# Two attention networks on 128 graphs: masks added by GpSimd in SBUF, the maxima moved behind the aggregate's statistics

**Trace summary.** One profiled execution on the slowest core, in us unless ns is written; L12 is line 12 of the kernel. 1 busy time (PEld: TensorE's weight loads), 2 busy tenths in 40 slices (PEclk: granted clock), 3 DMA queues, 4 the chain that ended last, 5 costly groups with the idle time before them and its releaser, 6 DMA issues.

```text
span 2465.8 us, 48330 instructions
## 1 busy us (share of the span) xinstructions
PE 2400.0 (97%) x16104; PEld 1695.9 (69%) x16104; DVE 2013.9 (82%) x7199; ACT 2025.9 (82%) x4205; POOL 1674.1 (68%) x1610
## 2 busy tenths in 40 slices
PE   5999999999999999999999999999999999999995
PEld 3666767777677767777677776777767776677764
DVE  6777888788878888878887789878888878888867
ACT  4868788888887888788888788878897879887876
POOL 3546676668776787666866678766785768765774
PEclk9999999999999999999999999999999999999997
DMA  6111221113211232112311132212221113211211
GB/s 194 27 35 40 69 56 23 39 44 82 57 39 23 53 86 52 31 39 57 82 35 40 31 78 69 40 27 57 68 67 25 39 44 82 57 35 27 50 43 63
DMA packets 299385, 129.89 MB, mean 53 GB/s; under 512 B 211072, under 2 KB 297856, under 8 KB 299136
## 3 DMA queue, kind: packets, MB, share of 16 engines
q1 hardware_dynamic: 294640, 122.21, 21.0%
q10 hardware_dynamic: 4496, 4.60, 0.6%
HBM read 59.66 MB, written 16.78 MB: 31 GB/s over the span
## 4 chain that ended last, share of the span: by engine, by line
PE 82%; DVE 6%; ACT 6%; POOL 4%; issue 1%; DMA 0%; ACTq 0%; DVEq 0%; POOLq 0%; SPq 0%
PE psY L558 35%; PE psH L542 30%; PE psG L521 6%; PE psG L542 4%; PE psT L515 2%; PE psT L508 2%; PE psG L623 1%; PE psT L623 1%; ACT psH L753 1%; PE psT L510 1%; ACT ghi L753 1%; ACT rr L731 1%; ACT xs L731 1%; POOL rb L1325 1%; POOL xs L1300 1%
## 5 line engine op out<-in xcount | busy, mean ns | idle before, releaser
L558 PE MATMUL psY<-w2h,ghi 128*128 128x256 f16 x3072 | 838.0, 273 | 8.3 <-DVE rr L953 4.4
L558 PE MATMUL psY<-w2l,ghi 128*128 128x256 f16 x3072 | 837.9, 273 | 0.0
L558 PE MATMUL psY<-w2h,glo 128*128 128x256 f16 x3072 | 837.9, 273 | 0.0
L753 ACT ACTIVATE ghi<-psH,b1col 128x512 f16<-128x512 f32 x672 | 463.9, 690 | 312.4 <-PE psH L542 308.8
L943 DVE TENSOR_TENSOR glo<-psH,ghi 128x512 f16<-128x512 f32 x672 | 458.6, 684 | 253.7 <-ACT psH L753 253.6
L542 PE MATMUL psH<-hth,w1h 128*128 128x512 f16 x1344 | 510.4, 380 | 6.1 <-DMA htl<-nhl 5.9
L542 PE MATMUL psH<-htl,w1h 128*128 128x512 f16 x1344 | 510.3, 380 | 0.0
L542 PE MATMUL psH<-hth,w1l 128*128 128x512 f16 x1344 | 510.1, 380 | 0.0
L753 ACT ACTIVATE psH<-psH,b1col 128x512 f32<-128x512 f32 x672 | 444.9, 662 | 0.0
L558 PEld LDWEIGHTS psY<-w2h,ghi 128*128 128x128 f16 x3072 | 300.7, 98 | 105.0 <-DVE glo L943 8.2
L558 PEld LDWEIGHTS psY<-w2l,ghi 128*128 128x128 f16 x3072 | 300.8, 98 | 94.4
(11 more groups left out here) (190 smaller groups left out, 4716.5 us busy)
## 6 DMA issues: line engine op xcount, KB each, us to landing
x<-in_x_dram SPq DMA_DIRECT2D x32, 512.0 KB, 4.9
out_dram<-ob SPq DMA_DIRECT2D x30, 512.0 KB, 2.9
xin<-in_x_dram SPq DMA_DIRECT2D x28, 512.0 KB, 3.6
adj<-in_adj_dram SPq DMA_DIRECT2D x31, 256.0 KB, 3.3
adjin<-in_adj_dram SPq DMA_DIRECT2D x30, 256.0 KB, 4.0
xs<-in_x_dram SPq DMA_DIRECT2D x4, 512.0 KB, 10.5
x<-in_L_gnn_W_dram SPq DMA_DIRECT2D x4, 512.0 KB, 7.4
hth<-nhl SPq DMA_TRANSPOSE x96, 3.2
```

The lines of the kernel that those rows point to most:

```text
L558: last = pe.matmul(psY[b // 2][:, b % 2 * D:(b % 2 + 1) * D], g[:, c, b * P:(b + 1) * P], w[:, l, c, :], start=(c == 0 and n == 0 and b % ...
L753: last = act.activation(dst, bank[:], ACT.Gelu, bias=b1col[:, layer(k), m:m + 1], scale=1.0 / WSCALE)
```

**Old kernel.**

| what | before |
|---|---|
| median of 3 runs | 2466.08 us (2465.97 to 2467.18) |
| the profiled execution | 2467.64 us, its span 2465.8 us |
| granted TensorE clock, mean | 0.991 of full speed |
| PE busy | 2400.0 us, 97% |
| VectorE, ScalarE, GpSimd busy | 2013.9, 2025.9, 1674.1 us (82%, 82%, 68%) |
| chain that ended last, by engine | PE 82%, DVE 6%, ACT 6%, POOL 4% |
| a GpSimd operation on 128x1024 (L1325) | 2364 ns, 96 times |
| TensorE's idle time until DVE rr L953, glo L943, pts L1109 | 4.4, 2.8, 5.2 us in all |

**Computes.**

```python
mask = adjacency_matrix + eye(n) > 0                    # first network, three layers
scores = si[:, :, None] + sj[:, None, :] + attn_b[l]
scores = where(scores >= 0, scores, 0.2 * scores)
attn = softmax(where(mask, scores, -inf))
h = layernorm(x + einsum('bij,bjd->bid', attn, x), g1[l], beta1[l])
ff = gelu(h @ W1[l] + b1[l]) @ W2[l] + b2[l]
x = layernorm(h + ff, g2[l], beta2[l])

e = leaky_relu(f1 + f2.T, 0.2)                          # second network, one layer
attn = softmax(where(adj == 0, -1e9, e))
x = x + elu(attn @ relu(layernorm(x)))
```

**Modification.** The mask product goes out of both calls of `score_rows` inside the loop (the drain at the end keeps it). The masks, which were 1 where there is no edge, are now held as -2^100 there and 0 elsewhere, which takes the first network's mask a second VectorE operation in each group. GpSimd adds them to `rl` and `lrl` after ScalarE wrote these, and VectorE waits for that sum. VectorE's maximum of the second network moves from step 0, ahead of `gelu_parts(it, k, 0)`, to step 2, behind the statistics of the aggregate and `gelu_parts(it, k, 1)`; that of the first network moves behind `residual`.

```diff
--- before.py
+++ after.py
@@ -308,6 +308,9 @@
         sj_ps = sem("sj_ps")
         kcol_ok = sem("kcol_ok")
         kink_ok = sem("kink_ok")
+        mask_raw = sem("mask_raw")
+        row_ok = sem("row_ok")
+        l_row = sem("l_row")
         max_ok = sem("max_ok")
         probs = sem("probs")
         pt_ps = sem("pt_ps")
@@ -505,10 +508,13 @@
             def score_rows(cols, mask, done, bank=psT):
 
                 for b in range(GB):
-                    pe.matmul(bank[:, b * P:(b + 1) * P], cols[:, b:b + 1].broadcast_to((P, P)), ident[:],
-                              start=(b == 0), stop=False, is_transpose=True, skip_group_check=True)
-                pe.matmul(bank[:], big_eye[:], mask[:].rearrange("p b j -> p (b j)"), start=False, stop=True,
-                          skip_group_check=True).then_inc(done, 1)
+                    last = pe.matmul(bank[:, b * P:(b + 1) * P], cols[:, b:b + 1].broadcast_to((P, P)), ident[:],
+                                     start=(b == 0), stop=(mask is None and b == GB - 1), is_transpose=True,
+                                     skip_group_check=True)
+                if mask is not None:
+                    last = pe.matmul(bank[:], big_eye[:], mask[:].rearrange("p b j -> p (b j)"), start=False, stop=True,
+                                     skip_group_check=True)
+                last.then_inc(done, 1)
 
             def turn_probs(src, done, bank=psT):
                 for b in range(GB):
@@ -583,8 +589,7 @@
                         if has(it, k + 1):
                             pe.wait_ge(pt_ok, stage(it, k + 1, 1, 1))
                         pe.wait_ge(l_cols, group(it, q, 2, 1))
-                        pe.wait_ge(mask1_ok, group(it, q, 1, 1))
-                        score_rows(lscol, mask1, l_sj)
+                        score_rows(lscol, None, l_sj)
                     if step == 0 and phase == 0 and has_group(it, q - 1):
                         pe.wait_ge(l_probs, group(it, q - 1, 1, 1))
                         if has(it, k + 1):
@@ -607,10 +612,8 @@
                             pe.wait_ge(l_max, group(it, q, 1, 1))
                         if phase == 0 and has_group(it, q - 1):
                             pe.wait_ge(l_pt_ok, group(it, q - 1, 1, 1))
-                        if layer(k + 2) == 0:
-                            pe.wait_ge(mask0_ok, group(it, (k + 2) // PER * SLOTS + (k + 2) % PER, 1, 1))
                         pe.wait_ge(score_cols, stage(it, k + 2, 2, 1))
-                        score_rows(scol[(k + 2) % SLOTS], mask0[(k + 2) % SLOTS], sj_ps)
+                        score_rows(scol[(k + 2) % SLOTS], None, sj_ps)
                     if step in (3, 5) and phase == 0 and has_group(it, q - 1):
                         half = int(step == 5)
                         if half == 0:
@@ -1030,10 +1033,10 @@
                         else:
                             dve.wait_ge(adj_in, landed(it, g))
                         dve.tensor_tensor(mask0[g % SLOTS][:], first_adj[g] if first(it, k + 2) else adjin[:], neg_eye[:].rearrange("p (a j) -> p a j", a=1)
-                                          .broadcast_to((P, GB, P)), ALU.is_le).then_inc(mask0_ok, 1)
-                    if step == 0 and l1 and phase == 2:
-                        dve.wait_ge(l_kink, group(it, q, 1, 1))
-                        scores_and_max(lrl, lv, lnmax).then_inc(l_max, 1)
+                                          .broadcast_to((P, GB, P)), ALU.is_le).then_inc(mask_raw, 1)
+                        dve.wait_ge(mask_raw, group(it, g, 1, 1))
+                        dve.tensor_scalar(mask0[g % SLOTS][:], mask0[g % SLOTS][:], -BIG, None,
+                                          ALU.mult).then_inc(mask0_ok, 1)
                     if step == 1 and has(it, k + 1):
                         for b in range(GB):
                             if b % 2 == 0:
@@ -1044,13 +1047,16 @@
                         mean_var(st1, mv1).then_inc(y_ok, 1)
                     if step == 1 and l1 and phase == 1:
                         second_half(it, k, q, 0)
+                    if step == 2 and l1 and phase == 2:
+                        dve.wait_ge(l_row, group(it, q, 1, 1))
+                        scores_and_max(lrl, lv, lnmax).then_inc(l_max, 1)
+                    if step == 2 and has(it, k - 1):
+                        residual(it, k - 1)
                     if step == 2 and has(it, k + 2):
-                        dve.wait_ge(kink_ok, stage(it, k + 2, 1, 1))
+                        dve.wait_ge(row_ok, stage(it, k + 2, 1, 1))
                         scores_and_max(rl, vv, nmax).then_inc(max_ok, 1)
                         if first(it, k) and k == -2:
                             low_w1(0)
-                    if step == 2 and has(it, k - 1):
-                        residual(it, k - 1)
                     if step == 2 and has(it, k + 1):
                         if has(it, k):
                             dve.wait_ge(rb_ok, stage(it, k, 2, 1))
@@ -1099,7 +1105,10 @@
                     if step == 3 and l1 and phase == 1:
                         second_half(it, k, q, 1)
                         dve.wait_ge(adj1_in, group(it, q, 16, 16))
-                        dve.tensor_scalar(mask1[:], adj1[:], 0.0, None, ALU.is_equal).then_inc(mask1_ok, 1)
+                        if at_end(it, k):
+                            dve.tensor_scalar(mask1[:], adj1[:], 0.0, None, ALU.is_equal).then_inc(mask1_ok, 1)
+                        else:
+                            dve.tensor_scalar(mask1[:], adj1[:], 0.0, -BIG, ALU.is_equal, ALU.mult).then_inc(mask1_ok, 1)
                     if step == 7 and has(it, k + 2):
                         dve.wait_ge(probs, stage(it, k + 2, 1, 1))
                         dve.wait_ge(pt_ps, stage(it, k + 2, 1, 1))
@@ -1283,6 +1292,10 @@
                     pool.wait_ge(x_ok, stage(it, k - 2, 2, 1))
                     pool.wait_ge(x1_ok, group(it, (k - 2) // PER * SLOTS + s, 1, 1))
                     pool.tensor_tensor(x1[s][:], x1[s][:], rr[:], ALU.add).then_inc(x_ok, 1)
+                if l1 and phase == 2:
+                    pool.wait_ge(l_kink, group(it, q, 1, 1))
+                    pool.wait_ge(mask1_ok, group(it, q, 1, 1))
+                    pool.tensor_tensor(lrl[:], lrl[:], mask1[:], ALU.add).then_inc(l_row, 1)
                 if has(it, k + 1):
                     pool.wait_ge(probs, stage(it, k + 1, 1, 1))
                     apart(pool)
@@ -1294,6 +1307,11 @@
                     pool.tensor_tensor(ln1[:, 0, :], mv1[:, :, 1], eps_sq[:], ALU.add).then_inc(ln1_small, 1)
                     pool.wait_ge(ln1_small, stage(it, k + 1, 2, 1))
                     pool.tensor_tensor(ln1[:, 1, :], ln1[:, 0, :], mhalf[:], ALU.pow).then_inc(ln1_small, 1)
+                if has(it, k + 2):
+                    pool.wait_ge(kink_ok, stage(it, k + 2, 1, 1))
+                    if layer(k + 2) == 0:
+                        pool.wait_ge(mask0_ok, group(it, (k + 2) // PER * SLOTS + (k + 2) % PER, 1, 1))
+                    pool.tensor_tensor(rl[:], rl[:], mask0[(k + 2) % SLOTS][:], ALU.add).then_inc(row_ok, 1)
                 if has(it, k - 2) and layer(k - 2) < L - 1:
                     s = (k - 2) % SLOTS
                     pool.wait_ge(x_ok, stage(it, k - 2, 2, 1))
```

**Forecast.** The prediction took TensorE, busy 97% of the span, to bound the loop: 2466 - 27 (mask products) + 56 (phase 2 bank waits) + 13 (phase 0 bank waits) = 2508 us, range 2480 to 2535 us.

**Outcome.** The kernel now needs 6.9% more time.

The median rose from 2466.02 us (now of four runs) to 2635.18 us (2632.35 to 2639.75 in four runs), a ratio of 1.0688 (95% interval 1.0673 to 1.0703). The profiled execution took 2634.31 us, with a span of 2632.5 us and a mean granted clock of 0.987. The predicted 2508 us and its range of 2480 to 2535 us were far too low; the direction was right.

What follows compares the result with a forecast made beforehand.

Steps and rivals of the forecast that it cites:

- The mask products are worth 27 us on TensorE: In the loop, 96 + 28 mask products leave TensorE, each saving the 0.22 us between starts: 27 us gained.
- In phase 2 TensorE waits 2.0 us for the bank in each of 28 windows, 56 us: In phase 2, TensorE waits for psT until the second network's later maximum has read it: mean 2.0 us, 56 us lost.
- In phase 0 it waits 0.45 us, 13 us: In phase 0, TensorE waits for psT until the first network's maximum, behind GpSimd's sum: 0.45 us in 28 windows, 13 us.
- The later exponentials stay within the slack of the activations: Exponentials behind the later maxima should stay within the activations' slack; no cost was put on this in the sum.
- Each wait costs its own length: In the sum, TensorE's waits for psT counted at their length, 56 and 13 us, with nothing behind TensorE giving phase 2's back.

**Why the prediction was wrong: the slack behind the exponentials was not there.**

**The main cause.** VectorE's first-network maximum came later in each window, and the work behind it had no slack for that: maximum, exponentials, high and low half of the normalised rows, then the subtraction that gives `glo`, for which TensorE waits. In the changed kernel ScalarE stood 186.8 us before the table load of the exponentials until that maximum was there (1.4 us before), and TensorE waited 62.8 us for `glo` (2.8 us before), beside 79.0 us for the PSUM bank `psT` that both networks' scores share. (`glo` is the low f16 half of the feed-forward block's hidden values.) Both halves of the change are each enough: without any mask in the loop, the new places of the maxima alone took 2686.25 us against 2444.41; with GpSimd's sums and both maxima at the old places the kernel took 2637.93 us, and with everything 2635.18 us. With the sums alone it was mostly the residual, which stands behind the maximum there, that came late: TensorE waited 97.8 us for it. The costs overlap and do not add, so taking back one move gained at most 18.6 us.

How little slack there was stands in the trace of the kernel before, in the phase 1 window in which the changed kernel then waited 2.54 us for `glo`:

```profile
1290.87 0.60 PE L508 MATMUL psT<-ident,scol 128*128 128x128 f32 x4
...
1293.05 0.29 DVE L933 CUSTOM_DVE_ANT_0 vv<-psT,rl 128x128 f32<-128x128 f32 x1 [0.53 <-ACT rl L738]
...
1294.28 1.28 ACT L745 ACT_TABLE_LOAD   x1
...
1299.34 1.19 DVE L961 TENSOR_TENSOR nhl<-yb,nhl 128x1024 f16<-128x1024 f32 x1
...
1302.17 1.37 DVE L943 TENSOR_TENSOR glo<-psH,ghi 128x512 f16<-128x512 f32 x2
...
1303.24 0.27 PE L558 MATMUL psY<-w2h,ghi 128*128 128x256 f16 x1
```

The first of the two subtractions takes 0.69 us and so ended at 1302.86; the product that uses it began 0.38 us later. That was the whole slack. Counted from the start of TensorE's score products in the same window, the links of the chain moved like this:

| start, us after the score products | before | after |
|---|---|---|
| first network's maximum | 2.18 | 4.64 |
| table load of the exponentials | 3.41 | 5.67 |
| low half of `nhl` | 8.47 | 10.54 |
| subtraction that gives `glo` | 11.30 | 14.13 |

The subtraction came 2.83 us later against a slack of 0.38 us. Of the 2.83 us, 0.76 us is the low half itself, which took 1.95 us instead of 1.19 beside a GpSimd operation. This window is one of the six with the longest waits; in most phase 1 windows TensorE waited 1.1 us.

Point by point:

- *The mask products are worth 27 us on TensorE.* Nearly right. Without the products and with nothing in their place the kernel took 23.2 us less.
- *In phase 2 TensorE waits 2.0 us for the bank in each of 28 windows, 56 us.* Right: 54.0 us in 28 waits. The sequence (activation, subtraction, four maxima) was right too.
- *In phase 0 it waits 0.45 us, 13 us.* Mis-sized: 25.0 us in 27 waits, 0.9 us each. The forecast's own times give 1270.4 - 1269.8, some 0.6 us, not 0.45. GpSimd's sum was well sized, 1.15 us against 1.2. But GpSimd was not free as early as in the kernel before: in a phase 0 window its operation on `ln` ahead of the sum began 2.64 us after TensorE's score products, before 1.73 us after them. In 28 windows GpSimd also waited, 6.9 us in all, for the second VectorE operation that the first mask now takes, which the forecast left out. So VectorE waited 1.00 us for the sum in that window. With the moves alone, without the sum, TensorE's wait was 10.2 us in all.
- *The later exponentials stay within the slack of the activations.* This step failed. It was put at nothing, without a number. What it left out is the chain from the exponentials over both halves of `nhl` to `glo`, whose slack was 0.38 us in the window above, and TensorE's waits for `glo` rose by 60 us.
- *Nothing was said of VectorE waiting in the residual.* In the new order VectorE waits there, ahead of the maximum, for TensorE's second product: 140.7 us in all, 1.4 us before. That time had been filled by the maximum. With the first maximum ahead of the residual again the wait for `glo` fell to 20.8 us, but VectorE waited 235.7 us for GpSimd and TensorE 44.1 us for the residual's `rr`, total 2616.58 us. So the residual too was just in time before (4.4 us of waits), and with GpSimd's sum in the chain the order of the two only chooses which of them is late.
- *Each wait costs its own length.* Not quite. A product takes 273 ns but the next one starts 109 ns after it, so a wait counted from the end of one product hides another 0.16 us: for the 135 waits of the three large groups, an estimated 22 us. And the mean granted clock of 0.987 against 0.991 means an estimated 68 against 44 us at half clock (twice one less the mean, times the span), 12 us of loss.

The ledger of the profiled spans, 2632.5 - 2465.8 = 166.7 us: idle time of TensorE 143.8 more, an estimated 22 us hidden behind the products, 12 us of clock, less 23 us of mask products: 155 us. Some 12 us are not attributed. The forecast had a rise of 42 us, 125 us less than the spans show: the wait for `glo` is 60 us of that, what the waits hide behind the products 22 us, the phase 0 waits 12 us, the clock 12 us, the mask products 4 us, other idle time 5 us, less 2 us in phase 2, and the 12 us that are not attributed.

Two things are open. How much of the 62.8 us comes from GpSimd holding VectorE's low half (149.7 us busy, 120.5 before) was not measured apart, nor was it where the sums alone were added (165.9 us). And the rank of the two halves of the change has no single answer: in the changed kernel's order VectorE waits only 29.0 us for the sums, which points to the moves, but with the moves undone the sums, with the second operation on the mask, cost 193.5 us by themselves (2637.93 less 2444.41).

**What to carry to other kernels.**

On a kernel whose bounding engine is 97% busy, "within the slack" is a term of the sum and needs its number: follow the moved result through every engine until the bounding one uses it, and note how early each link was. A wait that is filled with other work (the maximum while TensorE finished the second product) looks like no wait in the profile; moving the filler away brings it back. When two parts of a change lengthen the same chain, undoing one shows little, and only the four combinations show what each is worth.

**What was not expected of the hardware.**

- **VectorE and GpSimd exclude each other for some operations.** A dot product of two SBUF operands took 0.42 us, and 2.55 us when a GpSimd sum of 128x1024 had begun 0.19 us earlier. The low half of `nhl`, also of two SBUF operands, took a mean of 1255 ns before and 1559 ns after; in the phase 1 window told above it took 1.95 us and ended 1.09 us after the GpSimd operation that was running when it began. The subtraction for `glo`, with one operand in PSUM, kept its 684 ns in both kernels. The Trainium skill, SBUF — State Buffer, section on the two separate sides, says that the two engines share one port pair as an exclusive lock, that a VectorE operation with two SBUF inputs needs it against a GpSimd operation that reads SBUF, and that whichever starts first keeps it for its whole instruction; the traces agree. In the changed kernel GpSimd's sum on `rb` began after the dots had ended (they were busy 44.4 us in all, and only one of them took over 2 us), while with the moves alone one dot was held like this in 28 of the 29 sets of four (102.1 us). That kernel, its mask products included, was 82 us slower than the one with the sums (2717.31 against 2635.18), and without the mask products 51 us slower (2686.25). That the longer dots account for this difference is likely but was not shown apart.
- **Some of the waits cost clock.** After a wait of 2.54 us the granted clock was 0.50, 1.2 GHz, in the stretch from 1311.8 to 1315.2 us, and the products started 0.21 us apart instead of 0.11. In the changed kernel such a stretch followed each of the six waits of 2.54 and 2.55 us, and none of the 54 waits of 1 to 2 us between 100 and 2400 us. The kernels with the longest waits for `glo` (up to 3.2 and 3.4 us) had the lowest mean clock: 0.968 and 0.974, against 0.991 before. The sum of the waits does not decide it: with only the second maximum put back TensorE waited 106.6 us for `glo`, at most 2.6 us at a time, and the mean clock of that execution was 0.991.
